# A transformer kernel whose first chunk is reordered: constant products, token loads, splits and transposes

### What does this kernel compute?

```python
def moe_forward(x, w_gate_router, w_gate_proj, w_up_proj, w_down_proj):   # E=8, F=96, D=256, top 2
    scores = jnp.einsum('bsd,ed->bse', x, w_gate_router)
    topk_scores, topk_idx = jax.lax.top_k(scores, TOP_K)
    topk_probs = jax.nn.softmax(topk_scores, axis=-1)
    weights = jnp.sum(topk_probs[..., None] * jax.nn.one_hot(topk_idx, E, dtype=x.dtype), axis=-2)
    gate = jnp.einsum('bsd,efd->bsef', x, w_gate_proj)
    up = jnp.einsum('bsd,efd->bsef', x, w_up_proj)
    hidden = jax.nn.silu(gate) * up
    out = jnp.einsum('bsef,edf,bse->bsd', hidden, w_down_proj, weights)
    return out
...
x = x + 0.5 * ffn(layernorm(x), router, gate, up, down)      # x: 4 x 1024 x 256, float32
x = x + attention(layernorm(x), WQ, bQ, WK, bK, WV, bV, proj)
x = x + 0.5 * ffn(layernorm(x), router, gate, up, down)
```

### What does the change do?

The constant products before the first transposes go from 11 to 15, and three more follow each pair of token tiles' transposes. The first four token tiles are issued on two queues, two on each; the identity and the router weights move to SyncE's queue behind them. ScalarE splits the large gate and up weights before it copies the first logits and makes the first SiLU. VectorE finds the first chunk's top two ahead of the second chunk's statistics, and GpSimd makes the first token weights ahead of the second chunk's rstd. The transposes of the second chunk follow the fourth block instead of the third, its router product the fifth instead of the first half of it; the weight transposes move ahead by one product. In chunk 1 the next transposes follow the second and the fourth output block (`late`), not the first and the third. Chunks 1 and 2 leave TensorE's loop.

```diff
@@ -213,9 +213,9 @@
             self.nc.vector.tensor_scalar(buf["xn"][:, k, :], self.x[:, k, :], buf["mv"][:, k, 0:1],
                                          buf["rstd"][:, k:k + 1], ALU.subtract, ALU.mult).then_inc(self.xn_done, 1)
 
-    def transposes_by_tile(self, pe, banks):
-
-        for t in range(CT):
+    def transposes_by_tile(self, pe, banks, tiles):
+
+        for t in tiles:
             pe.wait_ge(self.xn_done, t + 1)
             for k, bank in enumerate(banks):
                 last = self.nc.tensor.transpose(bank[:, t * P:(t + 1) * P], self.buf["xn"][:, t, k * P:(k + 1) * P],
@@ -382,8 +382,10 @@
             @block.sync
             def _(sp):
                 if load is not None:
-                    for t in range(CT):
+                    for t in range(0, CT, 2):
                         sp.dma_start(x[:, t, :], load["x"][:, t, :]).then_inc(tile_in[t], 16)
+                    sp.dma_start(ident[:, :], load["ident"]).then_inc(id_in, 16)
+                    sp.dma_start(raw_rt[:, :, :], load["w_router"]).then_inc(rt_in, 16)
                     sp.dma_start(iota[:, :], load["iota"]).then_inc(small_in, 16)
                     for c in range(1, CHUNKS):
                         sp.dma_start(x[:, c * CT:(c + 1) * CT, :], load["x"][:, c * CT:(c + 1) * CT, :]).then_inc(x_in, 16)
@@ -421,8 +423,8 @@
                 pool.wait_ge(prep.consts_set, 2)
                 for h in range(CT // 2):
                     prep.rstd_of_pair(pool, h)
+                prep.token_weights(pool, 0, None)
                 prep.rstd_of(pool, 1)
-                prep.token_weights(pool, 0, None)
             def add_head_group(i, r):
                 total = load["attn"][("wq", "proj")[i]][0]
                 flat = total.rearrange("p g d -> p (g d)")
@@ -471,9 +473,9 @@
         @block.scalar
         def _(act):
             if load is not None:
-                act.dma_start(ident[:, :], load["ident"]).then_inc(id_in, 16)
+                for t in range(1, CT, 2):
+                    act.dma_start(x[:, t, :], load["x"][:, t, :]).then_inc(tile_in[t], 16)
                 act.dma_start(raw_gu[:, :, 0:P], load["w_gate"][:, :, 0:P]).then_inc(gate_in[0], 16)
-                act.dma_start(raw_rt[:, :, :], load["w_router"]).then_inc(rt_in, 16)
                 act.dma_start(raw_gu[:, :, F:F + P], load["w_up"][:, :, 0:P]).then_inc(up_in[0], 16)
                 act.dma_start(raw_gu[:, :, P:F], load["w_gate"][:, :, P:F]).then_inc(gate_in[1], 16)
                 act.dma_start(raw_gu[:, :, F + P:2 * F], load["w_up"][:, :, P:F]).then_inc(up_in[1], 16)
@@ -532,25 +534,25 @@
                 prep.xt_high(act, 0, 0, 0, misc_ps)
                 prep.xt_high(act, 0, 0, 1, banks["q"][0][:, :])
                 weight_high(UP0_READY)
+                weight_high(GATES_READY)
+                prep.logits_out(act, 0, misc_ps)
                 silu(0, 0)
-                prep.logits_out(act, 0, misc_ps)
-                weight_high(GATES_READY)
+                weight_high(UPS_READY)
                 prep.pair_weights(act, 0)
                 silu(0, 1)
-                weight_high(UPS_READY)
                 silu(0, 2)
-                prep.xt_high(act, 1, 1, 0, early_ps)
                 hi(0, 0, 0)
-                prep.xt_high(act, 1, 1, 1, misc_ps)
                 hi(0, 0, 1)
                 silu(0, 3)
+                prep.xt_high(act, 1, 1, 0, early_ps)
+                prep.xt_high(act, 1, 1, 1, misc_ps)
+                hi(0, 0, 2)
+                silu(0, 4)
                 prep.logits_out(act, 1, misc_ps)
-                hi(0, 0, 2)
                 hi(0, 0, 3)
-                silu(0, 4)
+                silu(0, 5)
                 prep.pair_weights(act, 1)
                 hi(0, 0, 4)
-                silu(0, 5)
                 hi(0, 0, 5)
             else:
                 chunk(0, 0, False, first=True)
@@ -621,7 +623,7 @@
                         residual(c - 1, k)
                     if k == 0:
                         low(c, par, 1)
-                    if not last and not first and k % (CT // KD) == 0:
+                    if not last and not first and k % (CT // KD) == late:
                         prep.xt_low(dve, c + 1, 1 - par, k // (CT // KD), misc_ps)
                 if not (isinstance(c, int) and c + 2 >= CHUNKS):
                     prep.statistics(dve, c + 2)
@@ -649,25 +651,25 @@
                 prep.xt_low(dve, 0, 0, 1, banks["q"][0][:, :])
                 weight_low(GATE0_READY)
                 weight_low(UP0_READY)
-                prep.statistics(dve, 1)
                 weight_low(GATES_READY)
                 dve.wait_ge(small_in, 16)
                 prep.top_two(dve, 0, misc_ps)
                 gate_up(0, 0)
-                prep.normalise(dve, 1)
+                prep.statistics(dve, 1)
                 gate_up(0, 1)
                 weigh(0, 0)
-                prep.xt_low(dve, 1, 1, 0, early_ps)
                 weigh(0, 1)
+                prep.normalise(dve, 1)
                 low(0, 0, 0)
                 gate_up(0, 2)
                 weigh(0, 2)
+                low(0, 0, 1)
+                prep.xt_low(dve, 1, 1, 0, early_ps)
                 prep.xt_low(dve, 1, 1, 1, misc_ps)
-                low(0, 0, 1)
-                weight_low(UPS_READY)
                 gate_up(0, 3)
                 low(0, 0, 2)
                 weigh(0, 3)
+                weight_low(UPS_READY)
                 prep.top_two(dve, 1, misc_ps)
                 gate_up(0, 4)
                 low(0, 0, 3)
@@ -740,7 +742,7 @@
                 if not made:
                     up(c, par, fb)
 
-            def chunk(c, par, first, last):
+            def chunk(c, par, first, last, late=False):
                 hidden(c, par, 0, made=first)
                 if first:
                     prep.transposes(pe, c + 1, 0, misc_ps)
@@ -750,7 +752,7 @@
                 for t in range(CT):
                     if not first and not (put_off and last and t >= CT - KD):
                         down(c - 1, 1 - par, t)
-                    if not last and not first and t % (CT // KD) == 0:
+                    if not last and not first and t % (CT // KD) == late:
                         prep.transposes(pe, c + 1, t // (CT // KD), misc_ps)
                 hidden(c, par, 2)
                 if not last:
@@ -765,11 +767,16 @@
                 hidden(c, par, 5)
 
             if load is not None:
+                def run_in(n):
+                    for _ in range(n):
+                        nc.tensor.matmul(up_ps[1], warm["ones"][:, 0:P], warm["ones"], start=True, stop=True)
+
                 pe.wait_ge(warm["ones_set"], 1)
-                for _ in range(11):
-                    nc.tensor.matmul(up_ps[1], warm["ones"][:, 0:P], warm["ones"], start=True, stop=True)
+                run_in(15)
                 pe.wait_ge(id_in, 16)
-                prep.transposes_by_tile(pe, (misc_ps, banks["q"][0][:, :]))
+                for t in range(0, CT, 2):
+                    prep.transposes_by_tile(pe, (misc_ps, banks["q"][0][:, :]), (t, t + 1))
+                    run_in(3)
                 product(gate_ps[0], slice(0, P), 0, {
                     0: [(whigh, GATE0_READY), (prep.xt_hi_done, 1)], 1: [(prep.xt_hi_done, KD)],
                     KD: [(prep.xt_lo_done, 1)], KD + 1: [(prep.xt_lo_done, KD)],
@@ -783,21 +790,24 @@
                 product(up_ps[1], slice(F + P, F + 2 * P), 0, {0: [(whigh, UPS_READY)],
                                                                2 * KD: [(wlow, UPS_READY)]}).then_inc(up_made, 1)
                 gate(0, 0, 2)
+                weight(0, 0)
                 up(0, 0, 2)
+                gate(0, 0, 3)
+                up(0, 0, 3)
                 prep.transposes(pe, 1, 0, early_ps)
-                weight(0, 0)
                 pe.wait_ge(prep.gap_done, 1)
                 prep.transpose(1, 1, misc_ps)
-                gate(0, 0, 3)
-                up(0, 0, 3)
+                gate(0, 0, 4)
+                up(0, 0, 4)
                 prep.logits(pe, 1, 1, misc_ps)
-                gate(0, 0, 4)
+                gate(0, 0, 5)
                 prep.logits_by_token(pe, 1, misc_ps)
-                up(0, 0, 4)
-                hidden(0, 0, 5)
+                up(0, 0, 5)
+                chunk(1, 1, False, False, late=True)
+                chunk(2, 0, False, False)
             else:
                 chunk(0, 0, True, False)
-            with pe.Fori(0, (CHUNKS - 2) // 2) as j:
+            with pe.Fori(0 if load is None else 1, (CHUNKS - 2) // 2) as j:
                 chunk(2 * j + 1, 1, False, False)
                 chunk(2 * j + 2, 0, False, False)
             chunk(CHUNKS - 1, 1, False, True)
```

### Where does the old version spend its time?

One profiled execution on the slowest core, in us unless ns is written; L12 is line 12 of the kernel. 1 busy time (PEld: TensorE's weight loads), 2 busy tenths in 40 slices (PEclk: granted clock), 3 DMA queues, 4 the chain that ended last, 5 costly groups with the idle time before them and its releaser, 6 DMA issues. The chain is left out here.

```text
span 666.4 us, 11307 instructions
## 1 busy us (share of the span) xinstructions
PE 650.6 (98%) x4051; PEld 563.2 (85%) x4051; DVE 453.7 (68%) x1263; ACT 242.9 (36%) x519; POOL 120.4 (18%) x197
## 2 busy tenths in 40 slices
PE   7989999999999998999999999999999999999998
PEld 4778978889787897999999998887888978889788
DVE  5975666857657466876876857767686666766553
ACT  4422242323323333444444444444232333323321
POOL 2111140313102403321321302101011010100100
PEclk7989999999999999999999999999999999999999
DMA  7480003000000000000000000000000000000101
GB/s 241 134 250 2 1 0 94 0 0 0 0 0 1 1 1 0 2 0 2 0 2 0 2 2 0 2 0 1 33 1 32 0 31 31 0 31 0 33 0 64
DMA packets 17016, 16.67 MB, mean 25 GB/s; under 512 B 1744, under 2 KB 16464, under 8 KB 16976
## 3 DMA queue, kind: packets, MB, share of 16 engines
q1 hardware_dynamic: 15472, 14.51, 6.9%
q10 hardware_dynamic: 1504, 1.65, 0.8%
HBM read 11.96 MB, written 4.19 MB: 24 GB/s over the span
## 5 line engine op out<-in xcount | busy, mean ns | idle before, releaser
L304 PE MATMUL s<-xt_hi,gu_hi 128*128 128x512 f32 x384 | 124.7, 406 | 0.6 <-ACT xt_hi L156 0.6
L304 PE MATMUL s<-xt_lo,gu_hi 128*128 128x512 f32 x384 | 121.4, 397 | 0.0
L304 PE MATMUL s<-xt_hi,gu_lo 128*128 128x512 f32 x384 | 121.0, 396 | 0.0
L582 DVE TENSOR_TENSOR moe_gu<-moe_sg,s 128x512 f32<-128x512 f32 x96 | 65.8, 685 | 79.6 <-PE s L304 47.6
L496 ACT ACTIVATE moe_h_hi<-moe_hid 128x512 fp32r<-128x512 f32 x96 | 60.7, 632 | 157.4 <-DVE moe_hid L588 156.6
L731 PE MATMUL q<-dn_hi,moe_h_hi 128*128 128x256 f32 x384 | 110.6, 288 | 0.8 <-DVE moe_h_lo L593 0.8
L731 PE MATMUL q<-dn_hi,moe_h_lo 128*128 128x256 f32 x384 | 108.5, 283 | 0.0
L731 PE MATMUL q<-dn_lo,moe_h_hi 128*128 128x256 f32 x384 | 108.5, 282 | 0.0
L304 PEld LDWEIGHTS s<-xt_lo,gu_hi 128*128 128x128 f32 x384 | 72.5, 189 | 17.7 <-DVE xt_lo L237 0.3
L304 PEld LDWEIGHTS s<-xt_hi,gu_lo 128*128 128x128 f32 x384 | 72.3, 188 | 17.7
L304 PEld LDWEIGHTS s<-xt_hi,gu_hi 128*128 128x128 f32 x384 | 68.9, 189 | 16.0 <-issue 1.2
(11 more groups left out here) (203 smaller groups left out, 1058.1 us busy)
## 6 DMA issues: line engine op xcount, KB each, us to landing
x<-in_x SPq DMA_DIRECT2D x7, 512.0 KB, 3.5
out<-x SPq DMA_DIRECT2D x7, 512.0 KB, 2.9
moe_raw_gu<-in_wq SPq DMA_DIRECT2D x3, 512.0 KB, 8.1
moe_raw_gu<-in_proj SPq DMA_DIRECT2D x3, 512.0 KB, 5.1
wq_proj<-in_w_down SPq DMA_DIRECT2D x1, 768.0 KB, 11.5
moe_raw_gu<-in_w_gate ACTq DMA_DIRECT2D x1, 640.0 KB, 7.7
moe_raw_gu<-in_w_up ACTq DMA_DIRECT2D x1, 640.0 KB, 9.6
x<-in_x SPq DMA_DIRECT2D x4, 128.0 KB, 3.1
```

The source lines that it names most:

```text
L304: last = self.nc.tensor.matmul(out, self.w[a][:, k, block_of], b[:, par, k, :], start=i == 0, stop=i == len(terms) - 1)
L582: nc.vector.tensor_tensor(gu[:, fb % 2, :], sg[:, fb % 2, :], up_ps[fb % 2], ALU.mult).then_inc(gu_done, 1)
```

### What were the times without the change?

| | before |
|---|---|
| median of 3 runs | 667.71 us (665.84 to 668.02) |
| the profiled execution: its own time, its span | 668.25 us, 666.4 us |
| TensorE busy | 650.6 us (98%) |
| VectorE busy | 453.7 us (68%) |
| ScalarE busy | 242.9 us (36%) |
| GpSimd busy | 120.4 us (18%) |
| large gate weights, issue to landing | 7.7 us |
| large up weights, issue to landing | 9.6 us |
| down weights, issue to landing | 11.5 us |

### What was expected?

The prediction took TensorE to bound the kernel at the opening as elsewhere; its terms summed as 5.0 + 1.6 - 0.8 - 0.5 = 5.3 us gained. It gave 662.4 us, 8 times in 10 between 658.8 and 665.8.

### Did it help?

Change in run time: -0.74%.

| | before | after |
|---|---|---|
| median | 667.03 us (665.84 to 668.02, 4 runs) | 661.96 us (661.64 to 662.68, 4 runs) |
| profiled execution: its time, its span | 668.25 us, 666.4 us | 662.04 us, 660.2 us |

The ratio is 0.9926, with a 95% interval of 0.9905 to 0.9947: 5.1 us faster by the medians. The two profiled spans lie 6.2 us apart, because the profiled execution before was 1.2 us above its median.

A forecast was written before the change was run, and what follows sets the result against it.

The forecast's parts named there:

- The router's wait of 1.35 us: TensorE before the second chunk's router product: the 1.35 us wait goes, hidden behind other work.
- The reason given: Second chunk: the router product comes one product pair later, about 2.8 us on the clock, so its wait is hidden.
- The wait of 1.98 us for the third chunk's tokens and 1.7 us of lower clock behind it: TensorE at the third chunk's normalised tokens: 1.98 us wait and 1.7 us clock loss from 40 to 50 us both go.
- The opening: Start to second gate product: earlier tokens and higher clock; TensorE goes on near 15.0, 1.6 us sooner than 16.57.
- a fall of the clock: Opening, behind the wait for the first logits' copy: may cost 1.7 us, counted about half, 0.8 us off the gain.
- a wait of almost 2 us for the copy of the first logits: Opening: the copy, behind the large up weights' split, ends at 14.7; TensorE, done near 12.8, waits almost 2 us.
- That the constant products hold the clock: Opening: constant products hold the higher clock, so the three products from 9.70 need some 4.1 us instead of 6.9.
- Half a microsecond for VectorE: VectorE, nearly full from 19.5 to 30 us: half a microsecond taken off the gain.

### Why was the prediction right, and where its terms were off?

The forecast was 662.4 us, faster; measured were 661.96. The main cause is that TensorE, which bounds this kernel, waits less and no longer runs at the lower clock level in the first 54 us: the third block of chunk 1, the second of the eight chunks, begins at 47.61 us instead of 54.07. In the profiled execution before, the granted clock was 0.73 from 5.8 to 12 us, 0.77 from 12 to 19.5 and 0.83 from 40 to 50; after, it was 1.00 in all three. Waits of 1.35 and 1.98 us are gone, and one of 0.88 is new. Three parts of the change bring that, of similar size. With the constant products and the opening loads both put back, the kernel took 664.15 us, 2.19 more than the changed kernel; with the first chunk's order put back 663.75, 1.79 more; with chunk 1's transposes put back 663.67, 1.71 more. That sums to 5.7 us, against 5.1 us between the medians; the median of the kernel before was itself between 667.03 and 667.96 in three sets of runs. Put into the kernel before by themselves, the late transposes of chunk 1 gained 1.99 us (0.7 to 2.9). That chunks 1 and 2 left TensorE's loop was not tested alone; from 60 to 200 us neither trace lists a wait of TensorE, in the loop or out of it.

- **The router's wait of 1.35 us** was forecast to go. Right: it went, and it came back as 1.33 us with the first chunk's old order. The reason given, that the router product comes one product pair later, is not what the traces show: the transposes moved later by as much, and one block of products, some 2.9 us, stands between the last transpose and the router product in both kernels. What changed is VectorE's order. Before, it made the second low half of those tokens at 27.12 us, 3.18 behind the first; after, right behind the first, done at 25.2, ahead of TensorE's need at 26.34. TensorE's and VectorE's orders were not put back separately, so this is read from the traces. The old order also brought three short waits of 1.14 us in sum; that trace started half a microsecond sooner, and by the medians the part was worth 1.79 us.
- **The wait of 1.98 us for the third chunk's tokens and 1.7 us of lower clock behind it** were forecast as 3.7 us. This term was mis-sized, by two steps. The forecast overlooked what stood behind the wait: VectorE's residual, which frees the output bank, comes after the normalising in its list, and once TensorE no longer waits for the tokens it waits 0.88 us for that residual. With the transposes put back that wait is gone. And the clock's part is not a steady loss. With the transposes put back in the changed kernel TensorE waited 2.13 us, longer than before, at a granted clock of 1.00 from 40 to 50 us; eight of nine executions show 1.00 throughout. The part measured 1.71 us.
- **The opening** was forecast at 1.6 us, less 0.8 for a fall of the clock, so 0.8 us: tokens nearly 1 us sooner and the higher clock, then a wait of almost 2 us for the copy of the first logits, which stands behind the split of the large up weights. It measured 2.19, and 2.84 by the second gate product of the two traces. The step that failed is that wait. It rested on one transfer time, 9.6 us in the profile before; after the change the same transfer took 7.9 us, the split began at 11.10, and the copy of the logits ended at 12.85, before TensorE needed it at 13.45 (the forecast had 12.8). Over eight profiled executions that transfer took 7.9 to 9.7 us, 8.1 to 9.7 with the loads queued as before and 7.9 to 9.6 with them on two queues, so the earlier landing is not shown to be the change's work. It was in part luck: with a transfer of 9.6 us the copy would have ended near 14.5 by an estimate from these rows (split from 12.8, copy done 1.75 later), and TensorE would have waited about 1.1 us.
- **That the constant products hold the clock** was right as far as it went, but they were not needed. With 11 constant products as before and the tokens on two queues the kernel took 661.97 us, the same as with 21. With 21 and the tokens on one queue it took 662.88, the clock at 1.00 as well. All executions of these two show a mean granted clock of 1.00 (five and seven). With both put back it fell in seven of eight, in the profiled one to 0.90 from 5.8 to 12 us and 0.85 from 12 to 19.5, 3.5 us at the lower level; the execution in which it did not fall took 663.12 us. Either part keeps TensorE's pauses short: the longest wait ahead of the first products was 1.72 us with both put back, 0.67 with the tokens early, and none is listed with the constant products alone. The earlier tokens also start the products sooner (8.92 instead of 9.96 us), which fits the 0.92 us. The Trainium skill ("TensorE: Matmul & The Clock Gate", section "What's actually happening") says that the window by which the clock is set is free-running and does not start with the kernel, so that the point at which the level changes varies, by half a microsecond either way. The traces agree that it varies, and by more: the same 15 constant products took 4.90 us in one trace and 6.25 in another, since they start 0.43 us apart, twice the later 0.22, until 4.27 us in the one and until 6.41 in the other. The granted clock reads 1.00 over these products in both traces, so that column does not show this first change.
- **Half a microsecond for VectorE** was not seen: from 9 to 41 us TensorE waits for VectorE for nothing that the profile lists.

So the total was met partly by luck, through errors of opposite sign: 2.0 us too much for the third chunk's tokens (3.7 against 1.71), 1.4 too little for the opening (0.8 against 2.19), 0.4 too little for the first chunk's order (1.35 against 1.79) and 0.5 for a loss on VectorE that did not come.

### What carries over to other kernels?

A wait is not gained whole when it goes: look at what the other engine does right after what was waited for, since that may be the next thing to be late (here 0.88 us of 1.98). Where two parts of a change may each do the same job, putting back one shows nothing of the pair; put back both. A transfer's landing in one profile is one draw of a spread of almost 2 us, and a forecast that hangs on it should take the spread into its range.

### What was not expected of the hardware?

The fall of the clock behind a pause is not set by that pause's length alone: it fell after 1.98 us before the change (0.83 from 40 to 50 us), and did not after 2.13 us at the same place in the order. One of the nine executions with the wait of 2.13 us took 665.65 us, 1.7 above the highest of the other eight; its mean granted clock was 0.997 and that of the others 1.00, so in it the clock fell, though where is not recorded. Much of the spread of the kernel before is of this kind. Its 37 executions measured beside the experiments, sorted by the mean granted clock:

| mean granted clock | executions | lowest to highest, us | median, us |
|---|---|---|---|
| 0.992 | 14 | 667.94 to 669.88 | 668.6 |
| 0.995 | 10 | 666.85 to 668.34 | 667.6 |
| 0.997 | 8 | 665.78 to 666.61 | 666.1 |
| 1.00 | 5 | 664.79 to 666.99 | 665.1 |

The profiled execution before shows 0.992. All four executions of the changed kernel show 1.00, with a median of 661.96. An estimate from these rows: some 3 us of the gain (665.1 - 661.96) are there without any fall of the clock, and the other 2 are what the lower level costs the kernel before in the median. Not all of the spread is the clock's: at 1.00 the five executions still lie 2.2 us apart, and with the late transposes alone two executions at 1.00 took 665.74 and 666.49 us, no less than others at 0.995.
